# New orders of an attention step on all engines: values split ahead of norms, output weights split in two halves at the step's beginning

**Profiler page.** One profiled execution on the slowest core, in us unless ns is written; L12 is line 12 of the kernel. 1 busy time (PEld: TensorE's weight loads), 2 busy tenths in 40 slices (PEclk: granted clock), 3 DMA queues, 4 the chain that ended last, 5 costly groups with the idle time before them and its releaser, 6 DMA issues.

```text
span 1457.2 us, 22830 instructions
## 1 busy us (share of the span) xinstructions
PE 1391.2 (95%) x7750; PEld 1157.5 (79%) x7750; DVE 1183.4 (81%) x2596; ACT 879.6 (60%) x2221; POOL 810.3 (56%) x822
## 2 busy tenths in 40 slices
PE   5988999999999999999999999999999899999998
PEld 4777888888788888888888888888888777767666
DVE  8988888988888888888888888888888987756662
ACT  6666666766676667666766676667667751233221
POOL 6565666666666666666666666666666630212211
PEclk9999999999999999999999999999999999999999
DMA  6110211121102110211121102111121203112111
GB/s 220 55 30 22 76 56 33 31 75 57 31 28 75 56 33 29 75 59 30 29 73 59 30 29 73 59 32 34 67 68 28 106 18 115 45 44 73 44 54 56
DMA packets 26768, 80.41 MB, mean 55 GB/s; under 512 B 9523, under 2 KB 10547, under 8 KB 23187
## 3 DMA queue, kind: packets, MB, share of 16 engines
q1 hardware_dynamic: 10258, 45.29, 8.6%
q0 software_dynamic: 16384, 33.59, 7.9%
HBM read 76.74 MB, written 2.10 MB: 54 GB/s over the span
## 4 chain that ended last, share of the span: by engine, by line
PE 45%; DVE 23%; POOL 11%; issue 9%; ACT 8%; another core or an unknown queue 3%; DMA 2%; SPq 0%; DVEq 0%; POOLq 0%; ACTq 0%
DVE probs L1460 6%; PE out_ps L893 5%; POOL kg L515 4%; ACT probs L1134 4%; PE turn_ps L714 3%; PE proj_ps L108 3%; PE proj_ps L110 3%; PE proj_ps L109 3%; DVE pt_lo L1485 3%; PE value_ps L108 3%; DVE rot_q L1411 3%; PE value_ps L110 3%; PE value_ps L109 3%; PE gu_ps L110 2%
## 5 line engine op out<-in xcount | busy, mean ns | idle before, releaser
L515 POOL DMA_INDIRECT kg<-kc,idx x256 | 268.2, 1048 | 253.8 <-issue 247.9
L1134 ACT ACTIVATE probs<-probs,shift,rstd 128x640 f32<-128x640 f32 x256 | 234.9, 918 | 208.3 <-DVE shift L1449 198.2
L525 POOL DMA_INDIRECT vg<-vc,idx x256 | 250.0, 977 | 109.5 <-issue 58.9
L1485 DVE TENSOR_TENSOR pt_lo<-turn_ps,pt_hi 128x512 fp32r<-128x512 f32 x320 | 217.8, 686 | 71.7 <-ACT pt_hi L1140 65.0
L1460 DVE CUSTOM_DVE_ANT_0 probs<-score_ps,mask 128x640 f32<-128x640 f32 x256 | 207.9, 815 | 57.0 <-remote 50.2
L1140 ACT ACTIVATE pt_hi<-turn_ps 128x512 fp32r<-128x512 f32 x320 | 187.8, 589 | 64.5 <-issue 37.7
L108 PE MATMUL proj_ps<-w_hi,xt_hi 128*128 128x512 f32 (+1 forms) x512 | 189.6, 370 | 12.8 <-DVE w_lo L1381 10.3
L714 PE MATMUL turn_ps<-cst,probs 128*128 128x128 f32 x1280 | 191.8, 272 | 2.9 <-DVE qt_lo L1437 2.6
L108 PE MATMUL score_ps<-kt_hi,qt_hi 128*128 128x320 f32 x512 | 167.6, 327 | 19.7 <-DVE row_max L1460 18.7
L714 PEld LDWEIGHTS turn_ps<-cst,probs 128*128 128x128 f32 x1280 | 157.0, 140 | 30.0 <-issue 2.8
L110 PE MATMUL proj_ps<-w_hi,xt_lo 128*128 128x512 f32 (+1 forms) x512 | 174.4, 341 | 0.0
(11 more groups left out here) (197 smaller groups left out, 3217.3 us busy)
## 6 DMA issues: line engine op xcount, KB each, us to landing
w_raw<-wqkv SPq DMA_DIRECT2D x7, 1536.0 KB
wo_raw<-wo SPq DMA_DIRECT2D x8, 1024.0 KB
wa_sb<-wa SPq DMA_DIRECT2D x7, 1024.0 KB, 4.8
kg<-kc,idx POOLq DMA_INDIRECT x256
vg<-vc,idx POOLq DMA_INDIRECT x256
wg_raw<-wg SPq DMA_DIRECT2D x2, 1376.0 KB
wu_raw<-wu SPq DMA_DIRECT2D x1, 2752.0 KB
wd_sb<-wd SPq DMA_DIRECT2D x1, 2560.0 KB, 9.7
```

The source lines that it names most:

```text
L515: pool.indirect_dma_start(kg[:, b % 2, c, :], None, kc, bass.IndirectOffsetOnAxis(ap=idx[:, b * NC + c:b * NC + c + 1], axis=0))\
L525: pool.indirect_dma_start(vg[:, b % 2, c, :], None, vc, bass.IndirectOffsetOnAxis(ap=idx[:, b * NC + c:b * NC + c + 1], axis=0))\
L1134: act.activation(row, row, ACT.Exp, bias=shift[:, h:h + 1], scale=rstd[:, b % 2, h:h + 1], accum_out=sums[:, h:h + 1])\
L1485: dve.tensor_tensor(pt_lo[:, at, :], turn_ps[1 - j % 2][:, :], pt_hi[:, at, :].bitcast(F32), ALU.subtract).then_inc(p_lo_done[j], 1)
```

**Starting point.**

- Time, median of 3: 1461.67 us (1461.36 to 1464.44)
- Profiled execution, its own time: 1459.09 us
- Span of the profiled execution: 1457.2 us
- Busy over the span: PE 95%, DVE 81%, ACT 60%, POOL 56%
- Granted TensorE clock (PEclk): 9 tenths or more in all 40 slices
- One group of 8 steps (634 to 775 us): 141.0 us: PE busy 136.4, DVE 120.3, ACT 95.4, POOL 90.6
- DMA: mean 55 GB/s

**Computes.**

```python
q, k, v = x @ Wq.T, x @ Wk.T, x @ Wv.T            # 4 query heads of 128 for each key head
q, k = rope(rmsnorm(q)), rope(rmsnorm(k))
k_all, v_all = concat(k_cache[pages], k), concat(v_cache[pages], v)   # 512 + 128 keys
probs = softmax(where(valid, q @ k_all.T * D**-0.5, -1e30))
attn = (probs @ v_all) @ Wo.T
x = x + feed_forward(attn)                        # silu gate with its smaller half cleared, up, down
x = x + int4_linear(adapter(x))
```

**Patch.** All engines' orders inside an attention step change; what is computed stays the same.

- GpSimd: the lo part of the values (split_v, of step s + 1) stands ahead of the norms (of step s + 3).
- TensorE: one quarter of the key and value projection stands ahead of the last values product and three behind the turned new key, where two and two stood.
- ScalarE: in b = 0 the hi part of the output weights is copied in two halves at the step's beginning, where one copy stood behind the third exponential; the copies of the turned probabilities 1 and 2 stand together ahead of the exponentials of heads 2 and 3; the first piece of the next weights is copied behind probabilities 4; the new key is copied ahead of the output; probabilities 0 and the values' hi part stand ahead of a piece of weights and of the squares.
- VectorE: each of the four kinds of step has a new order. In the common one the new key is rotated between the lo parts 1 and 2, the query is rotated ahead of the output's lo part, and the maxima of heads 0 and 1 stand together, with the lo part of probabilities 0 and the query's addition behind them. In b = 0 the two lo halves of the output weights stand at the beginning and behind the new key, and the normalisations are spread among the lo parts.

The diff, with the unchanged lines cut:

```diff
             gather_v(s + 2, b2)
...
             gather_k(s + 3, b3, g + (b + 3) // B)
-            norms(s + 3, b3)
         if s == STEPS - 3:
...
             split_v(s + 1, b1)
+        if live(s + 3):
+            norms(s + 3, b3)
...
     def front(i):
         wait(pool, ct_hi_done, i + 1)
...
             values(s, b, 3)
...
             turn_q(s + 2, b2)
+        if live(s + 3):
+            project_kv(s + 3, b3, g3, (0,))
         if live(s):
             values(s, b, 4)
-        if live(s + 3):
-            project_kv(s + 3, b3, g3, (0, 1))
         if s == TAIL:
...
         if live(s + 3):
-            project_kv(s + 3, b3, g3, (2, 3))
+            project_kv(s + 3, b3, g3, (1, 2, 3))
         if live(s + 1):
...
         if live(s + 2):
...
             wait(act, kv_projected, g * B)
...
-    def split_wo(g):
+    def split_wo(g, n):
+        hs = WO_HALVES[n]
         wait(act, wo_in, (g + 1) * 16)
         wait(act, o_projected, g * B)
-        act.activation(wo_hi[:, :, :], wo_raw[:, :, :], ACT.Copy).then_inc(wo_hi_done, 1)
-
-    def split_first_wo(n):
-        hs = WO_HALVES[n]
-        act.wait_ge(wo_in, 16)
-        half = act.activation(wo_hi[:, hs, :], wo_raw[:, hs, :], ACT.Copy)
-        if n:
-            half.then_inc(wo_hi_done, 1)
+        act.activation(wo_hi[:, hs, :], wo_raw[:, hs, :], ACT.Copy).then_inc(wo_hi_done, 1)
...
     def copy_q(s):
         wait(act, q_chunks, (s + 1) * Q_CALLS)
...
     def step(s, b, g):
...
         next_w = b == B - 4 and live(s + 4)
+        if b == 0 and s > 0:
+            split_wo(g, 0)
+            split_wo(g, 1)
         if live(s + 1):
...
             split_probs(s, b, 1)
-        if live(s + 1):
-            exps(s + 1, b1, (2,))
-        if live(s):
             split_probs(s, b, 2)
         if live(s + 1):
-            exps(s + 1, b1, (3,))
+            exps(s + 1, b1, (2, 3))
         if s == TAIL + 1:
             act.activation(warm[:, :], cst[:, C_PART:C_PART + 1], ACT.Silu)
-        if next_w:
-            split_w(g + 1, 0)
-        if b == 0 and s > 0:
-            split_wo(g)
         if live(s):
...
         if s == TAIL + 1:
...
             split_probs(s, b, 4)
...
             split_up(3)
+        if next_w:
+            split_w(g + 1, 0)
         if live(s + 3):
...
         if s == -3:
-            split_first_wo(0)
+            split_wo(0, 0)
         if live(s + 2):
...
         if s == -2:
-            split_first_wo(1)
+            split_wo(0, 1)
         if s == -1:
...
             split_q(s + 2)
+            split_new_k(s + 2)
         if live(s):
             split_o(s)
-        if live(s + 2):
-            split_new_k(s + 2)
         if live(s + 3):
...
         if s == TAIL:
...
             silu(0)
...
             front(2)
+        if live(s + 1):
+            split_probs(s + 1, b1, 0)
         if next_w:
...
         if live(s + 1):
-            split_probs(s + 1, b1, 0)
+            split_v(s + 1, b1)
         if live(s + 3):
...
             split_x(s + 5)
-        if live(s + 1):
-            split_v(s + 1, b1)
         if next_w:
...
         if live(s + 2):
...
     def split_wo(g, n):
         hs = WO_HALVES[n]
-        wait(dve, wo_hi_done, g + 1)
+        wait(dve, wo_hi_done, g * len(WO_HALVES) + n + 1)
         dve.tensor_tensor(wo_lo[:, hs, :], wo_raw[:, hs, :], wo_hi[:, hs, :].bitcast(F32), ALU.subtract)\
...
     def step(s, b):
...
         split_probs(s, b, 1)
+        rotate_k(s + 2, b2)
         split_probs(s, b, 2)
-        rotate_k(s + 2, b2)
         normalise(s + 1, b1, (0,))
...
         normalise(s + 1, b1, (1,))
...
         normalise(s + 1, b1, (3,))
...
         split_new_k(s + 2)
-        split_o(s)
         if live(s + 3):
             rotate_q(s + 3, b3)
-        maxima(s + 2, b2, (0,))
+        split_o(s)
+        maxima(s + 2, b2, (0, 1))
+        split_probs(s + 1, b1, 0)
         if live(s + 3):
             add_q(s + 3, b3)
-        split_probs(s + 1, b1, 0)
-        maxima(s + 2, b2, (1,))
         split_gate(s, 1)
...
     def step_with_wo(s, g):
-        rotate_k(s + 2, 2)
+        split_wo(g, 0)
         split_probs(s, 0, 1)
         split_probs(s, 0, 2)
-        normalise(s + 1, 1, range(REP))
+        rotate_k(s + 2, 2)
+        normalise(s + 1, 1, (0,))
         split_probs(s, 0, 3)
+        normalise(s + 1, 1, (1,))
         split_probs(s, 0, 4)
-        rotate_q(s + 3, 3)
+        normalise(s + 1, 1, (2,))
         split_cached_k(s + 2)
+        normalise(s + 1, 1, (3,))
         split_q(s + 2)
         split_new_k(s + 2)
-        split_wo(g, 0)
+        split_wo(g, 1)
         split_o(s)
-        split_wo(g, 1)
         maxima(s + 2, 2, (0, 1))
         split_probs(s + 1, 1, 0)
+        rotate_q(s + 3, 3)
         add_up(s, 0)
+        setup_left(s)
+        maxima(s + 2, 2, (2,))
         add_q(s + 3, 3)
-        setup_left(s)
-        maxima(s + 2, 2, (2, 3))
+        maxima(s + 2, 2, (3,))
...
     def step_with_first_w(s, b, g):
         b1, b2, b3 = b + 1, b + 2, b + 3
...
         split_w(g + 1, 0)
...
         split_q(s + 2)
-        split_o(s)
         split_new_k(s + 2)
         rotate_q(s + 3, b3)
+        split_o(s)
         maxima(s + 2, b2, (0,))
         split_w(g + 1, 1)
+        maxima(s + 2, b2, (1,))
         split_probs(s + 1, b1, 0)
-        maxima(s + 2, b2, (1,))
         add_up(s, b)
+        maxima(s + 2, b2, (2,))
         add_q(s + 3, b3)
-        maxima(s + 2, b2, (2, 3))
+        maxima(s + 2, b2, (3,))
...
     def step_with_last_w(s, b, g):
...
         split_probs(s, b, 1)
+        split_probs(s, b, 2)
+        split_w(g + 1, 2)
+        normalise(s + 1, b1, (0, 1))
+        split_probs(s, b, 3)
+        normalise(s + 1, b1, (2,))
+        split_probs(s, b, 4)
         rotate_k(s + 2, b2)
-        split_probs(s, b, 2)
-        normalise(s + 1, b1, (0, 1, 2))
-        split_probs(s, b, 3)
-        split_probs(s, b, 4)
-        split_w(g + 1, 2)
         split_cached_k(s + 2)
+        normalise(s + 1, b1, (3,))
         split_q(s + 2)
-        normalise(s + 1, b1, (3,))
         split_new_k(s + 2)
...
         rotate_q(s + 3, b3)
-        maxima(s + 2, b2, (0,))
+        add_q(s + 3, b3)
+        maxima(s + 2, b2, (0, 1))
+        add_up(s, b)
         split_probs(s + 1, b1, 0)
-        maxima(s + 2, b2, (1,))
-        add_q(s + 3, b3)
-        add_up(s, b)
         maxima(s + 2, b2, (2, 3))
...
     def first_late_step(s, b):
```

**Estimate beforehand.** TensorE was taken to bound the attention; its three waits, 25.5 us, scale to 32, of which two thirds, 21, less 4 for new waits leave 17: 1461.7 - 17 = 1445 us, range 1431 to 1459 us.

**Effect.** New time over old: 0.9704, so faster.

The kernel after takes 1418.7 us (median of 8, 1415.9 to 1422.3), beside 1461.6 for the kernel before (median of 8): a ratio of 0.9704, 95% interval 0.9690 to 0.9718, 43 us less.

The account below looks back on a forecast made before the run.

Parts of the forecast that it names:

- three waits of TensorE, about 32 us: Attention: TensorE's idle 25.5 us in three waits, scaled by 64/51 to about 32 us, is all new orders can win.
- The step on the row maximum: Common attention step: with maxima of heads 0 and 1 together, the second comes 1.2 us sooner, ending the 11.5 us wait.
- The step on the output weights: ScalarE, b = 0: the 1.90 us copy moves into 3.13 us idle, ending 0.7 us cases of the 8.8 us key-turn waits.
- The step on the values' lo part: GpSimd: the 5.2 us wait for the values' lo part shrinks, as it no longer stands behind 1.20 us of rstd.
- The 4 us taken off: Allowance for new small waits: output's lo part now follows the query's rotation and rstd comes later; 4 us off the gain.
- the rival of 1471 us: Output's lo part, behind the query's rotation, reaches output projection 0.4 us late, about 25 us: 1471 us; slower chance 0.10.

**Why the prediction was right in direction and wrong in size.**

**The main cause.** Most of the gain, some 31 of the 43 us, comes from VectorE's and ScalarE's new orders of the attention step together: the kernel before with these two alone took 1432.1 us beside 1463.0, a ratio of 0.979 where the whole change gives 0.970. Which of the other moves bring the remaining 12 us was not run. What the two orders end is more than one wait. Before, VectorE stood still for 1.47 us ahead of the first row maximum in the common steps (the stop; b = 1, 2, 3, 6 and 7; 42.6 us between 200 and 1100 us of the trace), so what follows that maximum on VectorE and ScalarE came late, and TensorE met the delay at the scores, where it waited for row maxima, and in steps with weights to split at the turning of the cached keys, where it waited for a lo part (the rest of a split operand, which VectorE subtracts). With VectorE's order of the common step alone put back into the kernel after, the stop was there again with 42.0 us, the common step went from 17.13 back to 17.67 us, and the time to 1444.6. With ScalarE's order alone put back the common step stayed at 17.12 us, but the steps from b = 3, 4, 5 and 7 (each taken from its output projection to the next one) grew by 0.4 to 2.4 us, and the time went to 1448.6. That the one delay travels from engine to engine in this way is read from the order of the rows; what makes VectorE's stop itself was not found.

**The step that failed: three waits of TensorE, about 32 us, as all that new orders can win.** The forecast took the time that TensorE stood idle in these waits as their price: 25.5 us between 200 and 1100 us, scaled to 64 steps, of which two thirds were to go. The share was nearly right, as the three fell to 9.6 us; the price was not. From start to start of TensorE's matmuls a wait marked 0.29 us cost 0.54: the tail of the matmul before it, which the next one usually overlaps, and the longer first matmul behind it count as busy. So over the whole trace TensorE's idle time fell by 23 us (66.0 to 43.1) and its busy time by 18 (1391.2 to 1372.9) with 7750 matmuls in both, 41 us together. The time of its weight loads did not move with the waits: 1157.5 us before and 1158.3 after. The Trainium skill (Trainium Kernel Development and Optimization, Performance Expectations) warns of the same row for another use: "matmul busy time (the `TensorMatrix` row) is a bad metric for how close a kernel is to roofline, because matmuls are pipelined", and goes by the share of peak arithmetic and by the weight loads' busy share instead; the trace agrees, as the matmuls' busy time fell here with no less work in it. The scaling was a little off as well: the first group of eight steps gave 8.6 us, the six in the middle 4.9 each and the last 6.2, so the middle of the attention does not stand for its ends.

**The step on the row maximum: with both maxima together this wait goes.** It went, from 18.7 to 2.8 us over the trace, and the pair of maxima by itself ended it too (2.0 us). What failed is its worth: with the pair alone the kernel took 1462.7 us beside 1460.1, as the turning of keys waited longer by 5.1 us and the common step became 17.98 us. A wait of TensorE told where the delay came out, not what made it.

**The step on the output weights: their copy moves into ScalarE's idle time, so the waits of the key turns go.** It stands in the change's name, and is worth nothing by itself: with the copies of the weights moved alone, and VectorE's order of b = 0 with them, the kernel took 1462.1 us beside 1460.1. The forecast misread its row: the 3.13 us of idle time lie ahead of the exponential of head 0, and the copies stand behind it. With them moved ScalarE still stood 3.13 us there, and they ran after it, for 2.00 us. The key turns' wait fell by 3.8 us between 200 and 1100 us, and waits for row maxima (2.0 us more) and of the values products for lo parts (3.8 us, where none was listed) took it back.

**The step on the values' lo part: this wait shrinks.** It grew, from 5.9 to 9.4 us over the trace. The forecast read only GpSimd's row and not what feeds it: VectorE now frees the weights' buffer sooner, the load of 1.5 MB starts 0.35 us behind the last gather of values, where it was 3.86, and GpSimd waits 5.63 us for that gather instead of 1.97. With this piece of weights split late again the kernel took 1411.3 us, with 3.8 us less in its steps than the kernel after, and TensorE's wait for the values' lo part was gone. The Trainium skill (Trainium Kernel Development and Optimization, Key Constraints) states that DMAs issued from the SP, ACT and POOL queues "run on the same 16 DMA engines and interleave"; here these engines were 95% busy in two microseconds of the collision. The values' place ahead of the norms was nevertheless the part that could least be left out: with GpSimd's norms ahead of the values' lo part again, and all else as after, the kernel took 1460.1 us. TensorE then waited 3.3 to 4.7 us for the lo part once in each group, and around the end of these waits its granted clock fell to half (the 1.2 GHz level) for 3.4 or 6.8 us, which slowed the matmuls behind them. With that piece of weights split late as well it was 1432.1 us, and the clock stayed up through all the steps; so the norms' place costs 1.2% without the early load and 2.9% with it.

**The 4 us taken off because the output's lo part now follows the query's rotation, and the rival of 1471 us.** The lo part is never late: TensorE's first matmuls of the output projection have no idle time ahead of them, before or after. The forecast had this move on the side of costs, and it is part of the order of VectorE that ends the stop; whether it is the very move is open. On the chips where the kernel before took 1460 us or more, VectorE waited over 1 us ahead of a maximum 32 to 35 times in a trace with its old order or with the pair of maxima alone, and 3 times at most with the new one. The run that was to single the move out, the old kernel with the pair and this move, took 1438.5 us on a chip where the kernel before itself took 1441.6.

The direction held, since TensorE does bound the attention (97% busy after) and its waits were what the orders changed. In part this was luck: of the three moves that were to bring the gain, two were worth nothing by themselves and the third's wait grew, while a move that was booked as a cost belongs to the order that carried most of the gain. The parts do not add up either: undoing VectorE's common step, ScalarE's order or GpSimd's costs 1.7%, 1.9% and 2.9% of the time before, together more than twice the whole gain of 3.0%; a part of the last two is the lower clock.

**What to carry to other kernels.**

In a pipeline of fixed orders price a wait from start to start of the bounding engine's instructions, and take the step's length from one marked instruction to the next, not from the idle column. Look at the granted clock behind a long wait before all of a loss is put down to the wait. Ask of every engine that feeds it where it stands still, as taking the last wait away alone only moves it. And when an order frees a buffer sooner, look at what load that starts and which small transfer it will run into.

**What the runs showed that was not expected.**

- VectorE's maximum of head 0 started 1.93 us after the end of that head's last matmul in the common steps before and 0.57 us after it in those after, with the same program on TensorE between the two points. Which move brings this about was not found; VectorE's stop for it is what the profile marks as "remote".
- One chip ran the kernel before in 1441.6 us, others in 1460 to 1463. Its profile was not taken there. On that chip the gain of the whole change was not measured, and if VectorE's stop does not come there, which is not shown, it would be smaller.
- With the norms first again TensorE's seven waits of 3.3 to 4.7 us each went with 3.4 or 6.8 us at half its granted clock. The length of the one wait does not tell when this comes: with ScalarE's order put back it came with four of six waits of 1.8 to 1.9 us, and in the kernel after it did not come with one of 2.45 us.
